# Rows spread by TensorE, query sums as product columns, and a new order in a fused vision block on eight cores

**Profiler page.** One profiled execution on the slowest core, in us unless ns is written; L12 is line 12 of the kernel. 1 busy time (PEld: TensorE's weight loads), 2 busy tenths in 40 slices (PEclk: granted clock), 3 DMA queues, 4 the chain that ended last, 5 costly groups with the idle time before them and its releaser, 6 DMA issues. The chain is left out here.

```text
span 235.8 us, 4292 instructions; the slowest of 8 cores (233.0 to 235.8 us)
## 1 busy us (share of the span) xinstructions
PE 210.7 (89%) x1438; PEld 162.0 (69%) x1438; DVE 200.1 (85%) x408; ACT 150.5 (64%) x349; POOL 142.4 (60%) x197
## 2 busy tenths in 40 slices
PE   7994598696799999999999999999998999999990
PEld 5641256375677888888887776778876877777780
DVE  2737979997999999998878998996999897986675
ACT  4345467979898766111233138788876889889850
POOL 5359945586769986797996781783239146244030
PEclk9997759799999999999999999999999999999997
DMA  6899200000000000000000000000000200020014
GB/s 133 137 248 337 122 3 4 0 0 3 0 0 3 1 1 3 0 0 3 0 0 0 3 0 1 3 1 0 3 1 0 92 1 3 0 90 3 0 44 136
DMA packets 4536, 8.13 MB, mean 34 GB/s; under 512 B 545, under 2 KB 3106, under 8 KB 4258
## 3 DMA queue, kind: packets, MB, share of 16 engines
q1 hardware_dynamic: 4368, 7.84, 11.7%
q10 hardware_dynamic: 146, 0.02, 0.0%
HBM read 5.75 MB, written 2.10 MB: 33 GB/s over the span
## 5 line engine op out<-in xcount | busy, mean ns | idle before, releaser
L460 PE MATMUL psP<-w1T,xs 128*128 128x512 f16 x128 | 32.3, 379 | 0.5 <-DVE xs L1603 0.5
L349 PE MATMUL psM<-xs,e_keys 128*128 128x256 f32 x128 | 29.8, 382 | 1.2 <-POOL e_keys L1134 1.2
L1608 DVE SCALAR_TENSOR_TENSOR e_keys<-psX,g2c,xs 128x512 f16<-128x512 f32 x32 | 23.5, 742 | 8.6 <-ACT xs L832 8.6
L478 PE MATMUL psM<-w2T,xs 128*128 128x256 f16 x128 | 29.3, 273 | 0.0
L478 PE MATMUL psM<-w2T,e_keys 128*128 128x256 f16 x128 | 29.3, 272 | 0.0
L349 PEld LDWEIGHTS psM<-xs,e_keys 128*128 128x128 f32 x128 | 23.4, 190 | 5.1 <-POOL e_keys L1134 2.2
L340 PE MATMUL psK<-wqk_hi,xT_hi 128*128 128x256 f16 x96 | 26.2, 273 | 0.7 <-DVE xT_lo L1463 0.7
L832 ACT ACTIVATE xs<-psX,g2c 128x512 f16<-128x512 f32 x32 | 21.5, 685 | 7.9 <-PE psX L468 7.1
L340 PE MATMUL psK<-wqk_lo,xT_hi 128*128 128x256 f16 x96 | 26.2, 273 | 0.0
L340 PE MATMUL psK<-wqk_hi,xT_lo 128*128 128x256 f16 x96 | 26.2, 273 | 0.0
L819 ACT ACTIVATE late<-psP,gelu_scale 128x512 f32<-128x512 f32 x32 | 22.0, 687 | 3.9 <-PE psP L460 3.2
(11 more groups left out here) (167 smaller groups left out, 556.4 us busy)
## 6 DMA issues: line engine op xcount, KB each, us to landing
late<-in_w SPq DMA_DIRECT2D x2, 1024.0 KB, 11.8
out<-y SPq DMA_DIRECT2D x6, 256.0 KB, 2.2
xpad<-in_x SPq DMA_DIRECT2D x3, 264.0 KB, 9.8
late<-in_wqk SPq DMA_DIRECT2D x1, 512.0 KB, 10.8
b_bc<-in_b SPq DMA_DIRECT2D x1, 512.0 KB, 11.5
out<-y SPq DMA_DIRECT2D x4, 128.0 KB, 1.9
bc<-in_bc SPq DMA_DIRECT2D x3, 128.0 KB, 11.7
late<-in_last SPq DMA_DIRECT2D x1, 384.0 KB, 13.5
```

Of the source, the lines that this page charges most:

```text
L349: ins = mm(psM[0][:, h * D:(h + 1) * D], e_keys[:, a % ER, t, h * P:(h + 1) * P], xs[:, a % XR, t, :], start=(a == 0 and t == 0 and h == 0 ...
L460: ins = mm(psP[s % 2][:], xa[:, h, t * P:(t + 1) * P], w1T[:, h, n], start=False, stop=(k == len(parts) - 1), skip_group_check=True)
L478: ins = mm(psM[t // 2][:, (t % 2) * D:(t % 2 + 1) * D], ga[:, c % HB, t * P:(t + 1) * P], w2T[:, c, :], start=(c == 0 and t % 2 == 0 and g ...
L1608: stt(g_lo[:, c % HB, :], psX[c % 2][:], g2c[:, c:c + 1], g_hi[:, c % HB, :], ALU.mult, ALU.subtract).then_inc(S["glo_done"], 1)
```

**Timings so far.**

| what | value |
|---|---|
| time, median of 3 runs | 237.47 us (236.85 to 237.81) |
| the profiled execution: its own time, and its span | 237.49 us, 235.8 us (core 6, the slowest) |
| spans of the 8 cores | 233.0 to 235.8 us |
| TensorE busy | 210.7 us (89%) |
| VectorE busy | 200.1 us (85%) |
| ScalarE busy | 150.5 us (64%) |
| GpSimd busy | 142.4 us (60%) |
| DMA, read and written | 5.75 MB and 2.10 MB |

**Reference program.**

```python
y = depthwise_conv3x3(x) + conv_b                     # 64 channels
y = gelu(y @ proj_w.T + proj_b)                       # 256 features a token, 4096 tokens an image
h = y * rsqrt(mean(y * y) + 1e-4) * norm_w

z = layernorm(h)
q, k, v = z @ Wq + bq, z @ Wk + bk, z @ Wv + bv       # 16 heads of 16
q = softmax(q, axis=-1); k = softmax(k, axis=-1)      # over the 16 features of a head
d_inv = 1 / (q * k.sum(tokens)).sum(-1)
context = k.T @ v                                     # 16 x 16 a head, over all tokens
h = h + ((q @ context) * d_inv + q) @ Wo + bo

f = layer_norm(layernorm(h), ln1_g, ln1_b)
f = gelu(f @ ternary(w1).T + b1)                      # 1024 features
out = h + layer_norm(f, ln2_g, ln2_b) @ ternary(w2).T + b2
```

**Patch.** The change has three parts.

1. The norm weights and the last row of the weights come as one row each (1 KB and 3 KB) over ScalarE's queue. TensorE multiplies them by a column of ones into PSUM, and ScalarE copies them out. The two loads that wrote 128 copies leave the big queue. The loads of bo and b2 become one.
2. A query unit is no longer normalised before it is used. The block matrix of the attention product gets 8 more columns per half, with ones for each head, so the product also gives the sum of each head's exponentials. One reciprocal takes both sums; GpSimd multiplies the queries by it before they are added (`normalise_q`). `head_sums`, `invert_sums` and `normalise` are gone for units 8 to 11.
3. The lists of all four engines are in a new order. Among other things `early_gelu` goes from the start to the place ahead of the first gelu of the feed-forward, the magnitudes of w1 and w2 are added later, and `centre_weights` stands ahead of `weigh`.

```diff
-    CC = P + HH
+    CC = P + 2 * HH
...
-                load(norm_bc, broadcast(0), "norm_in")
                 load_x(2)
                 load(wqk_n, wqk_in, "wqk_in")
-                load(w_last, last_in.to_broadcast([P, 3 * D]), "wqk_in")
                 load_x(3)
...
+                def spread_rows(k, free, count):
+                    pe.wait_ge(S["row_done"], 1)
+                    pe.wait_ge(S["norm_in"], 32)
+                    need(pe, S[free], count)
+                    if k == 0:
+                        mm(psX[0][:, 0:D], one_row[:], norm_row, start=True, stop=True, skip_group_check=True)
+                        ins = mm(psX[0][:, D:2 * D], one_row[:], last_row[:, 2 * D:3 * D], start=False, stop=True, skip_group_check=True)
+                    else:
+                        ins = mm(psK[0][:], one_row[:], last_row[:, 0:2 * D], start=True, stop=True)
+                    ins.then_inc(S["spread_rows_done"], 1)
...
                 def transpose_q(m, h, free, count):
                     if h == 0:
-                        pe.wait_ge(S["q_done"], 2 * m + 2)
+                        pe.wait_ge(S["exp_done"], GA + m + 1)
...
                     act.dma_start(cols[:], cols_in).then_inc(S["cols_in"], 16)
+                    act.dma_start(norm_row, bc_in[:, 0:D]).then_inc(S["norm_in"], 16)
+                    act.dma_start(last_row, last_in).then_inc(S["norm_in"], 16)
                     act.dma_start(brow[0:1, :], rows_in_).then_inc(S["rows_in"], 16)
...
+                def take_rows(k):
+                    act.wait_ge(S["spread_rows_done"], k + 1)
+                    if k == 0:
+                        fn(norm_bc, psX[0][:, 0:D], ACT.Copy).then_inc(S["rows_spread"], 1)
+                        fn(w_last[:, 2 * D:3 * D], psX[0][:, D:2 * D], ACT.Copy).then_inc(S["rows_spread"], 1)
+                    else:
+                        fn(w_last[:, 0:2 * D], psK[0][:], ACT.Copy).then_inc(S["rows_spread"], 1)
...
-                early_gelu()
+                bias_columns()
                 diagonal(0)
...
                 exps(11)
+                early_gelu()
                 gelu_g(0, 0)
...
+                def normalise_q(m, j):
+                    pool.wait_ge(S["rden_done"], T * m + 2 * j + 2)
+                    pool.wait_ge(S["qT_done"], 2 * m + 2)
+                    e = q_all[:, T * m + 2 * j:T * m + 2 * j + 2, :].rearrange("p t (n d) -> p t n d", d=HD)
+                    r = rden[:, 1, 2 * j:2 * j + 2, :, :].rearrange("p t h n -> p t (h n)").unsqueeze(3).to_broadcast([P, 2, NH, HD])
+                    tt(e, e, r, ALU.mult).then_inc(S["q_done"], 1)
...
                 constants()
                 split_vectors()
+                centre_weights(0)
                 weigh(0, 0)
                 weigh(0, 1)
-                centre_weights(0)
+                centre_weights(1)
                 epsilons(0)
-                centre_weights(1)
...
-                        ins = ts(kv[:, h, P:CC], mask[:].rearrange("p (n d) -> p n d", d=HD)[:, :, 0], m_sb[:, h, D - 1:D], None, ALU.mult)
+                        nc.vector.tensor_copy(kv[:, h, P + HH:CC], mask[:].rearrange("p (n d) -> p n d", d=HD)[:, :, 0])
+                        ins = ts(kv[:, h, P:P + HH], mask[:].rearrange("p (n d) -> p n d", d=HD)[:, :, 0], m_sb[:, h, D - 1:D], None, ALU.mult)
...
-                    nc.vector.reciprocal(rden[:, t, :, :], ps[:, :, P:CC]).then_inc(S["rden_done"], 1)
+                    need(dve, S["q_done"], 2 * (m - 1) + t // 2 + 1)
+                    nc.vector.reciprocal(rden[:, :, t, :, :], ps[:, :, P:CC].rearrange("p h (k n) -> p k h n", k=2)).then_inc(S["rden_done"], 1)
```

More of the change, by code:

```diff
@@ L251, in _ @@
                 load(wo[:], wo_in, "wvo_in")
-                load(bo_bc, broadcast(1), "bo_in")
-                load(b2_bc, broadcast(2), "b2_in")
+                load(bc[:, 1:3, :].rearrange("p k d -> p (k d)"), bc_in[:, D:3 * D].to_broadcast([P, 2 * D]), "bo_in")
                 load(b1_bc[:], b1_in.to_broadcast([P, HID]), "b1_in")
@@ L574, in _ @@
+                transpose_m("xTlo_done", 15)
+                logits(9, 1, "shift_done", 18)
+                context("xTlo_done", 16)
+                transpose_q(0, 0, "mT_out", 1)
+                transpose_q(0, 1, "kv_ready", 1)
+                attend(0, 0, "shift_done", 19)
+                attend(0, 1, "shift_done", 20)
+                transpose_q(1, 0, "qT_out", 1)
                 attend(0, 2, "num_done", 1)
+                transpose_q(1, 1, "qT_out", 2)
                 attend(0, 3, "num_done", 2)
-                transpose_q(1, 1, "kv_ready", 1)
@@ L585, in _ @@
[L585 to L590, removed]
+                output_product(0, 0, "num_done", 5)
+                output_product(0, 1, "num_done", 6)
+                attend(1, 2, "h2_done", 1)
+                transpose_q(2, 0, "yT_out", 1)
+                attend(1, 3, "h2_done", 2)
@@ L591, in _ @@
+                logits(11, 0, "num_done", 7)
+                fold_rows_in("num_done", 8)
+                transpose_q(2, 1, "yT_out", 2)
+                spread_folds("rows_out", 1)
+                transpose_y(1, 0, "qT_out", 5)
+                transpose_y(1, 1, "qT_out", 6)
                 logits(11, 1, "folded", 1)
[L592 to L595, removed]
+                transpose_x2(0, 0, "yT_out", 3)
@@ L602, in _ @@
                 up(0, 2)
+                attend(2, 2, "num_done", 9)
+                transpose_q(3, 1, "x2lo_done", 2)
+                attend(2, 3, "num_done", 10)
                 up(0, 3)
[L604 to L607, removed]
                 up(0, 4)
+                attend(3, 0, "num_done", 11)
+                transpose_g(0, 0, "qT_out", 7)
@@ L609, in _ @@
+                transpose_g(0, 1, "qT_out", 8)
                 up(0, 5)
-                transpose_g(0, 2, "glo_done", 1)
+                attend(3, 1, "num_done", 12)
+                up(0, 6)
+                transpose_y(2, 0, "glo_done", 1)
+                transpose_y(2, 1, "glo_done", 2)
                 down(0, 0)
+                up(0, 7)
                 down(0, 1)
-                up(0, 6)
-                transpose_y(2, 0, "glo_done", 3)
-                transpose_y(2, 1, "glo_done", 2)
@@ L651, in _ @@
+                transpose_x2(2, 1, "yT_out", 8)
                 down(1, 0)
-                transpose_g(1, 3, "yT_out", 8)
-                output_product(3, 0, "num_done", 15)
-                transpose_x2(2, 0, "glo_done", 11)
                 down(1, 1)
-                transpose_x2(2, 1, "glo_done", 12)
+                transpose_g(1, 2, "x2lo_done", 5)
+                transpose_g(1, 3, "x2lo_done", 6)
+                up(2, 0)
+                up(2, 1)
+                transpose_g(1, 4, "glo_done", 11)
@@ L891, in _ @@
                 gelu_y(4, 1)
+                take_xT(2, 0)
                 square_y(4, 0)
+                exps(0)
                 square_y(4, 1)
+                take_xT(2, 1)
                 norm_z(3, 0)
@@ L915, in _ @@
                 norm_z(4, 3)
+                gelu_y(6, 0)
+                gelu_y(6, 1)
+                square_y(6, 0)
+                square_y(6, 1)
+                take_xT(4, 0)
+                take_xT(4, 1)
+                norm_z(5, 0)
                 gelu_y(7, 0)
@@ L940, in _ @@
                 norm_z(7, 2)
+                exps(5)
                 norm_z(7, 3)
@@ L1005, in _ @@
                 take_yT(3, 0)
+                take_yT(3, 1)
                 square_g(1, 3)
-                take_yT(3, 1)
-                gelu_g(1, 6)
-                high_g(1, 2)
                 square_g(1, 4)
-                high_g(1, 3)
-                gelu_g(1, 7)
                 square_g(1, 5)
                 high_x2(2, 0)
+                gelu_g(1, 6)
+                square_g(1, 6)
                 high_x2(2, 1)
-                square_g(1, 6)
+                gelu_g(1, 7)
                 square_g(1, 7)
+                high_g(1, 2)
+                high_g(1, 3)
+                gelu_g(2, 0)
+                gelu_g(2, 1)
+                square_g(2, 0)
                 high_g(1, 4)
-                gelu_g(2, 0)
+                square_g(2, 1)
+                gelu_g(2, 2)
+                gelu_g(2, 3)
                 high_g(1, 5)
-                square_g(2, 0)
                 high_g(1, 6)
-                gelu_g(2, 1)
-                high_g(1, 7)
-                gelu_g(2, 2)
-                square_g(2, 1)
-                gelu_g(2, 3)
                 square_g(2, 2)
@@ L1274, in _ @@
                 mean_z(2)
+                centre_values(0)
                 epsilons(3)
+                weigh(4, 0)
+                weigh(4, 1)
+                centre_values(1)
                 power_z(3)
-                weigh(4, 0)
                 mean_z(3)
-                weigh(4, 1)
-                weigh(5, 0)
-                weigh(5, 1)
-                epsilons(4)
                 normalise(0, 0)
                 normalise(0, 1)
-                weigh(6, 0)
```

(151 more changed lines are left out.)

491 lines of the change are left out of this document (218 added, 273 removed).

**Forecast.** The prediction took the start, waiting for loads, and TensorE from about 72 us as bounds. Minus 2.5, minus 1, plus under 0.5 and perhaps minus 0.5 us summed to minus 3.5 to 4: 233.7 us, range 230.7 to 237.2.

**Outcome.** Run time went up by 2.4%.

The changed kernel is slower: 242.9 and 243.3 us, against a median of 237.64 us before. The ratio is 1.0238, with a 95% interval of 1.0193 to 1.0283, so it takes about 5.5 us more. In some executions the cores of one die show a lower clock than those of the other and the time is longer (here 245.8 and 261.6 us for the changed kernel); such runs are left out of every comparison of times.

The account below looks back on a forecast made before the run.

Parts of the forecast that it names:

- The start comes 2 to 3 us earlier, and most of that reaches the end: At the start, loads leaving the big queue end GpSimd's 2.77 us wait for the last row: minus 2.5 us.
- The price of the spreading: At the start, spreading matmuls and three copies: well under 1 us each, in engines that have gaps there.
- The query sums take work from VectorE and bring 1 us: From 125 to 140 us, four head sums and four reciprocals leave VectorE: minus 1 us.
- The 144 columns add less than 0.5 us: In the attention product, 32 products with 144 columns for 136 add less than 0.5 us.
- The new order may give another 0.5 us: In the first 70 us, where TensorE's gaps are largest, reordering may gain another 0.5 us.
- The way to the other side: Gelu table load, later norms and ternary weights open TensorE waits; early start used up: 239 us; slower by over 0.5%: 0.08.

Follow-up runs that it names:

- both parts in the old order: Rows spread by TensorE and query sums as columns, put into the kernel before with its old order of the four engine lists: 247.3 us, ratio 1.0388.

**Why the prediction was wrong.**

The forecast was 233.7 us, a gain of 3.8 us; measured were 243.1 us, a loss of 5.5 us. The main cause is two losses of TensorE, the engine that bounds this kernel. The larger lies in the middle: between 104 and 132 us the new order put a wait of 1.9 us for GpSimd and one of 0.5 us for VectorE on it, and behind them its clock fell to 1.2 GHz for a while on all 8 cores. The other lies at the start: behind the products that spread the rows, which use one row of 128, TensorE ran at 1.2 GHz from about 10 to 16 us on seven of eight cores. Three kernels show it. With the same products at the full height of 128 rows the median span of the cores fell from 240.1 to 238.0 us. With the middle cleared (GpSimd multiplies the last keys first and adds no bias while VectorE makes the key sums, and the ones for the query sums are copied early) it fell to 236.6 us. With both the median span was 234.4 us and the time 237.5 us, those of before.

- **The start comes 2 to 3 us earlier, and most of that reaches the end: this step failed.** The wait for the 128 copies of the last row did go: the weights were centred at 12.95 us in place of 17.13. But the start came later: the first gelu at 16.0 us in place of 11.3. The price of the spreading was the wrong term. I had taken products and copies as well under 1 us each, in engines with gaps there. The three copies took 0.4, 0.4 and 0.6 us. But the first pair of products took 1.6 us and the second 1.9 us on the profiled core, and TensorE has no gap there: it works from 5 us up to the projection that the first gelu waits for. I had read its gaps in the first ten slices as if they lay at the place of the new work. With products of the full height the first gelu came at 13.5 us: the clock made 2.5 us of the delay, and the products' work and place the other 2.2. That a delay of the start goes through was right: with the rows alone in the old order the first gelu was 5.8 us late and the last block 4.8 us.
- **The clock** was in no term of my sum. In the changed kernel the stretch from 12 to 18 us has it at 0.55 with TensorE busy for 6.00 of 6.00 us; before it was 1.00. The one core that kept its clock (first gelu 12.9 us) had a span of 237.8 us beside 239.9 to 240.6. The Trainium skill, page "TensorE: Matmul & The Clock Gate", section "What's actually happening", says that a monitor of TensorE's activity sets its clock, and that there are two levels. The two levels agree with this trace. Busy time alone does not foretell the drop: the records show the engine busy at both levels. What parted the run at 0.50 from the run at 1.00 was the number of rows in use (zeros in the other 127 were enough), with the clearing and the later loads that this needs.
- **The query sums take work from VectorE and bring 1 us: this step failed.** VectorE did get 3.6 us less busy, but in the old order the query sums cost 5.7 us (247.3 us with rows and query sums, 241.6 with the rows alone). They move GpSimd's multiplication of the queries from ahead of the attention product to behind it, into the chain from the sums to the output: with both parts in the old order TensorE waited 2.3 us for GpSimd there. The rest of the 5.7 us was not traced. What the query sums cost in the new order stays open, as no run has the new order without them.
- **The 144 columns add less than 0.5 us.** Right: 64 product records of 8 more columns, two cycles each at 2.4 GHz, are 0.43 us.
- **The new order may give another 0.5 us.** Undersized and one-sided. Against both parts in the old order (247.3 us) it gave back about 4 us. But it opened the waits of the middle, where both parts in the old order lost only 3.3 to 4.8 us and kept the clock, against 7.0 to 7.4 us here. GpSimd's list put three weighings ahead of a multiplication of the keys for which TensorE waits, and the new order moved a VectorE operation of 2,048 columns beside it: the multiplication took 3.10 us in place of 1.05, and TensorE's wait of 1.92 us ended as it did. At 1.05 us it would have been done at 109.9 us and TensorE asked for it at 110.1 us, an estimate from these rows; no run moved the VectorE operation alone. The list also put five bias additions in a row beside VectorE's key sums. With only the key multiplications moved forward the keys' product ended 3.7 us earlier and the end came no earlier (244.3 and 244.7 us), as the next wait grew from 0.5 to 3.3 us.
- **The small operations beside GpSimd.** With only the key multiplications moved forward, four operations of 8 elements took 1.04 to 1.31 us each while GpSimd added biases (1.23 us an addition), and with the middle cleared two took 0.36 us together with GpSimd idle. The Trainium skill, page "SBUF — State Buffer", section "Who interferes with whom", says that copies and products by a scalar in VectorE's two-port modes and GpSimd's instructions take one pair of ports exclusively, and that the one that comes second waits for the whole instruction of the other. This case's trace agrees: each small operation lasted about one addition.
- **The way to the other side** that I held strongest (239 us, by the table load of gelu and a later order of norms and ternary weights) named the wrong steps. The table load took 1.28 us at 13.40 us and ended 1.22 us before the first gelu could start. With the magnitudes of w1 and w2 back at their early place the kernel took 245.5 us, no gain.

Even with both losses mended the time is that of before and not 233.7 us. TensorE has 2.2 us more work than before: 1.7 us of spreading and 0.4 us of wider products.

**What to carry to other kernels.**

Work that is moved from a load to TensorE is priced at the place where it will stand, not by the engine's gaps on the page: look at what TensorE does there, who waits behind it, and at which clock it will run. Here products with a height of one row cost more by the clock of what followed (2.5 us at the first gelu) than by their own work (1.7 us); the same products over zero-filled rows kept it. After every fix, look at the next wait: here taking away a wait of 1.9 us made the next one grow from 0.5 to 3.3 us, and the gain came only when both were gone.

**What the runs showed of the hardware.**

- Of 8 cores of the changed kernel 7 ran at 1.2 GHz behind the one-row products, from 9.1 to 10.6 us up to 15.9 to 17.4 us, with TensorE busy throughout; with 128 rows, 127 of them zero, none of 8 did. The kernel before has one fp32 product of one row at that place too (7.02 us on its slowest core) and kept its clock, so one such product was not enough.
- The same instruction lists give cores whose spans differ by 4.1 us (235.2 and 239.3 us with the rows alone in the old order). The first gelus of these two cores already lie 4.0 us apart (13.5 and 17.5 us), one with the clock kept from 9 to 17 us and one without. The metric is the slowest core, so such a loss on one of eight cores is paid in full.
- Operations of 8 elements took up to 1.31 us on VectorE beside GpSimd's additions of 1.23 us. The other way round, two multiplications of GpSimd that take 1.06 us each took 4.1 us together beside VectorE's ternary comparison of 2,048 columns.
- Still open: why the clock falls on most cores and not on all. It was seen to differ from core to core, and not tried.
